# Routed tiles of two 64-slot parts with an expert each, computed in two column strips

### Which function is being tuned?

```python
x = x + tanh(g_xattn[0]) * attention(layernorm(x), ctx_512, ctx_512, Wc, bc)
h = layernorm(x)                                   # 2048 tokens x 512
routing = softmax(h @ gate_w.T)                    # 16 experts
topw, sel = top_k(routing, 2)
topw = topw / sum(topw)
combine = zeros((T, E)).at[arange(T)[:, None], sel].set(topw)
hmid = silu(einsum('th,eih->tei', h, w1)) * einsum('th,eih->tei', h, w3)   # inner width 128
hmid = hmid * combine[:, :, None]
moe_out = einsum('tei,ehi->th', hmid, w2)
shared = silu(h @ ws_gate.T) * (h @ ws_up.T) @ ws_down.T
x = x + tanh(g_ffn[0]) * (moe_out + sigmoid(h @ shared_gate_w.T) * shared)
```

### What was edited?

A tile of 128 slots is now made of two parts of 64 slots, and each part has an expert of its own. An expert's slots are rounded up to 64 and no longer to 128, so 40 tiles (4096/64 + 15 = 79 parts) hold every split. TensorE runs each part in its own column strip of 64 columns, for the up projection and for w2. The first part's weights are addressed by TensorE's register as before. The second part's weights are copied by ScalarE, which loads that expert's number into a register of its own, to a fixed place: w1 and w3 (128x1024) to one of two buffers in what was the part of xnT for the first 512 tokens, w2 (128x512) to one of two new buffers. The ring of gathered tiles has 3 places for 4, and hidT_parts moves to xnT. The router computes places in parts and finds the expert of 80 parts where it found that of 47 tiles.

```diff
@@ -26,7 +26,9 @@
 IC = IS // P
 TOPK = 2
 SPLIT_ORDER = (1, 0, 2, 3)
-NT = B * P * TOPK // P + E - 1
+PARTS = 2
+PW = P // PARTS
+NT = -(-(B * P * TOPK // PW + E - 1) // PARTS)
 EPS = 1e-5
 MACRO = 512
 NM = B * P // MACRO
...
@@ -164,7 +169,10 @@
 
         ws_parts = nc.alloc_sbuf_tensor_at("ws_parts", [P, 3, 2, DC, IS], F32R, offset=experts_at)
         x_parts = nc.alloc_sbuf_tensor_at("x_parts", [P, 2, DC, MACRO], F32R, offset=experts_at + 3 * 2 * DC * IS * 4)
-        hidT_parts = nc.alloc_sbuf_tensor_at("hidT_parts", [P, 2, 2, MACRO], F32R, offset=gathered_at)
+        xnT_later = nc.alloc_sbuf_tensor_at("xnT_later", [P, DC, B * P], F32R, offset=xnT_at)
+        hidT_parts = xnT_later[:, :, 0:MACRO].rearrange("p (i w) n -> p i w n", i=2)
+
+        w13_second = [xnT[:, :, u * 2 * I:(u + 1) * 2 * I] for u in range(2)]
 
         bank = [stack.enter_context(nc.psum_tensor(f"bank{i}", [P, 512], F32)) for i in range(8)]
         turn = [bank[4], bank[5]]
...
@@ -574,15 +584,20 @@
                     need(pe, hid_done, t - 2)
                     if t == 1:
                         need(pe, x1s_done, 1)
+                    need(pe, second_w13, t)
                     for c in range(DC):
-                        mm = pe.matmul(bank[4 + v][:, 0:2 * I], xgT[:, v, c * P:(c + 1) * P],
-                                       w13[:, bass.ds(expert[t - 1] * DC + c, 1), :], start=(c == 0), stop=(c == DC - 1))
+                        at = c * P + PW
+                        pe.matmul(bank[4 + v][0:PW, 0:2 * I], xgT[:, v, c * P:at],
+                                  w13[:, bass.ds(expert[t - 1] * DC + c, 1), :], start=(c == 0), stop=(c == DC - 1),
+                                  tile_position=(0, 0))
+                        mm = pe.matmul(bank[4 + v][PW:P, 0:2 * I], xgT[:, v, at:(c + 1) * P], w13_second[v][:, c, :],
+                                       start=(c == 0), stop=(c == DC - 1), tile_position=(0, PW))
                     mm.then_inc(up_done, 1)
                 if tile_has(t, 0):
                     need(pe, fetched[t % RING], t // RING * 16 + 16)
                     need(pe, xgT_saved, t - 1)
                     four_transposes(bank[u], gathered[:, t % RING, :]).then_inc(xgT_done, 1)
-                    expert[t] = pe.value_load(tile_expert[0:1, t:t + 1], min_val=0, max_val=E - 1)
+                    expert[t] = pe.value_load(part_expert[0:1, t * PARTS:t * PARTS + 1], min_val=0, max_val=E - 1)
                 if t == NT + 1:
 
                     shared_gate(1, 0)
...
@@ -591,8 +606,11 @@
                     need(pe, y_saved, t - 3)
                     if t < 4:
                         need(pe, x1s_done, t + 1)
-                    pe.matmul(bank[2 + u][:, :], hidT[:, u, :], w2[:, bass.ds(expert[t - 2], 1), :],
-                              start=True, stop=True).then_inc(y_done, 1)
+                    need(pe, second_w2, t - 1)
+                    pe.matmul(bank[2 + u][0:PW, :], hidT[:, u, 0:PW], w2[:, bass.ds(expert[t - 2], 1), :],
+                              start=True, stop=True, tile_position=(0, 0))
+                    pe.matmul(bank[2 + u][PW:P, :], hidT[:, u, PW:P], w2_second[:, u, :],
+                              start=True, stop=True, tile_position=(0, PW)).then_inc(y_done, 1)
 
             for t in range(NT + 2):
                 tile_step(t)
...
@@ -715,6 +733,13 @@
             for ic in range(1, IC):
                 silu_shared(0, ic)
 
+            act.wait_ge(experts_done, 1)
+            act.wait_ge(w13_loaded, 16)
+            act.wait_ge(w2_loaded, 16)
+            act.wait_ge(su_done, IC)
+            second = {}
+            w13_of = w13.rearrange("p (e c) n -> p e c n", e=E)
+
             def tile_step(t):
                 u, v = t % 2, 1 - t % 2
                 if tile_has(t, 1):
...
@@ -725,6 +750,14 @@
                     need(act, xgT_done, t + 1)
                     need(act, up_done, t - 1)
                     nc.scalar.activation(xgT[:, u, :], bank[u][:, :], ACT.Copy).then_inc(xgT_saved, 1)
+                    second[t] = act.value_load(part_expert[0:1, t * PARTS + 1:t * PARTS + 2], min_val=0, max_val=E - 1)
+                    need(act, up_done, t - 1)
+                    nc.scalar.activation(w13_second[u], w13_of[:, bass.ds(second[t], 1), :, :].rearrange("p a c n -> p (a c) n"),
+                                         ACT.Copy).then_inc(second_w13, 1)
+                if tile_has(t, 1):
+                    need(act, y_done, t - 2)
+                    nc.scalar.activation(w2_second[:, v, :], w2[:, bass.ds(second[t - 1], 1), :].rearrange("p a n -> p (a n)"),
+                                         ACT.Copy).then_inc(second_w2, 1)
 
             for t in range(NT + 2):
                 tile_step(t)
...
@@ -943,7 +976,7 @@
 
             dve.wait_ge(ranked, 1)
             then(nc.vector.tensor_reduce(count_e, bank[4][:, 0:B * E].rearrange("p (b e) -> p e b", b=B), AX.X, ALU.add))
-            then(nc.vector.tensor_scalar(tiles_e, count_e, 1.0 / P, (P - 1.0) / P - FLOOR, ALU.mult, ALU.add))
+            then(nc.vector.tensor_scalar(tiles_e, count_e, 1.0 / PW, (PW - 1.0) / PW - FLOOR_PART, ALU.mult, ALU.add))
             then(nc.vector.tensor_copy(tiles_int, tiles_e))
             then(nc.vector.tensor_copy(tiles_e, tiles_int))
             then(nc.vector.tensor_tensor(before.rearrange("p (a b) -> p a b", a=E), tri_e.rearrange("p (a b) -> p a b", a=E),
...
@@ -951,12 +984,13 @@
             then(nc.vector.tensor_reduce(start_e, before.rearrange("p (a b) -> p a b", a=E), AX.X, ALU.add))
             then(nc.vector.tensor_tensor(end_e, start_e, tiles_e, ALU.add))
 
-            then(nc.vector.tensor_scalar(place, bank[3][:, 0:B * E], 1.0 / P, -FLOOR, ALU.mult, ALU.add))
-            then(nc.vector.tensor_copy(full_int, place))
+            then(nc.vector.scalar_tensor_tensor(place.rearrange("p (b e) -> p b e", b=B),
+                                                start_e.unsqueeze(1).to_broadcast([P, B, E]), float(PW),
+                                                bank[3][:, 0:B * E].rearrange("p (b e) -> p b e", b=B), ALU.mult, ALU.add))
+            then(nc.vector.tensor_scalar(full_tiles, place, 1.0 / P, -FLOOR, ALU.mult, ALU.add))
+            then(nc.vector.tensor_copy(full_int, full_tiles))
             then(nc.vector.tensor_copy(full_tiles, full_int))
-            then(nc.vector.scalar_tensor_tensor(place, full_tiles, -1.0 * P, bank[3][:, 0:B * E], ALU.mult, ALU.add))
-            then(nc.vector.tensor_tensor(full_tiles.rearrange("p (b e) -> p b e", b=B), full_tiles.rearrange("p (b e) -> p b e", b=B),
-                                         start_e.unsqueeze(1).to_broadcast([P, B, E]), ALU.add))
+            then(nc.vector.scalar_tensor_tensor(place, full_tiles, -1.0 * P, place, ALU.mult, ALU.add))
             for table, result in ((place, slot_f), (full_tiles, tile_f)):
                 then(nc.vector.tensor_tensor(place_k, picked, table.unsqueeze(1).to_broadcast([P, TOPK, B * E]), ALU.mult))
                 then(nc.vector.tensor_reduce(result, place_k.rearrange("p k (b e) -> p k b e", b=B), AX.X, ALU.add))
...
@@ -977,11 +1011,11 @@
             hidden_shared(0, 2)
 
             then(nc.vector.tensor_tensor(passed.rearrange("p (t e) -> p t e", e=E),
-                                         end_e.unsqueeze(1).to_broadcast([P, NT, E]),
-                                         iota_t.unsqueeze(2).to_broadcast([P, NT, E]), ALU.is_le))
+                                         end_e.unsqueeze(1).to_broadcast([P, NT * PARTS, E]),
+                                         iota_s.unsqueeze(2).to_broadcast([P, NT * PARTS, E]), ALU.is_le))
             then(nc.vector.tensor_reduce(expert_f, passed.rearrange("p (t e) -> p t e", e=E), AX.X, ALU.add))
             then(nc.vector.tensor_scalar(expert_f, expert_f, E - 1.0, None, ALU.min))
-            nc.vector.tensor_copy(tile_expert[:, :], expert_f)
+            nc.vector.tensor_copy(part_expert[:, :], expert_f)
 
             dve.wait_ge(slots_done, 1)
             then(nc.vector.tensor_copy(token_f, bank[2][:, 0:NT]))
```

More of the change, by code:

```diff
@@ L36 @@
 STEPS = B + 7
-RING = 4
+RING = 3
 FLOOR = 0.5 - 0.5 / P
+FLOOR_PART = 0.5 - 0.5 / PW
 def need(eng, sem, value):
@@ L65, in flamingo_block @@
         xs = sb("xs", [P, B, D])
+        xnT_at = nc.sbuf_base
         xnT = sb("xnT", [P, DC, B * P])
@@ L75, in flamingo_block @@
         shared = sb("shared", [P, 4 * D])
-        gathered_at = nc.sbuf_base
         gathered = sb("gathered", [P, RING, D])
@@ L86, in flamingo_block @@
         slot_token = sb("slot_token", [P, NT], I32)
-        tile_expert = sb("tile_expert", [P, NT], I32)
+        part_expert = sb("part_expert", [P, NT * PARTS], I32)
+        w2_second = sb("w2_second", [P, 2, D])
         silu_c = sb("silu_c", [P, 2, I])
@@ L139, in flamingo_block @@
         place = own(B * E)
-        place_k = own(TOPK * B * E).rearrange("p (k n) -> p k n", k=TOPK)
```

(12 more changed lines are left out.)

### What did one profiled run look like?

How to read it: one execution, slowest core, us unless ns; L and a number is a source line. 1 busy time by engine, 2 the same in 40 slices (tenths; PEclk the granted TensorE clock), 3 DMA queues, 4 the chain that set the end, 5 groups by cost and what they waited for, 6 DMA issues and landing times.

```text
span 484.8 us, 8503 instructions
## 1 busy us (share of the span) xinstructions
PE 438.9 (91%) x2622; PEld 313.6 (65%) x2622; DVE 286.7 (59%) x659; ACT 209.6 (43%) x745; POOL 181.8 (38%) x206
## 2 busy tenths in 40 slices
PE   2179899899999897989999999999999999999997
PEld 2156566666656654443777777777777578888885
DVE  2558998998998835971333333333333677856513
ACT  1487998899799804000222222222222532212111
POOL 2267577667757500020233323332230077740000
PEclk9999999999999998999999999999999999999999
DMA  6616352233220107928345555455453258760202
GB/s 190 180 45 203 110 190 67 80 91 96 72 82 22 46 23 281 434 72 361 114 155 166 173 161 163 159 172 174 152 159 125 87 153 274 240 201 1 87 0 87
DMA packets 27529, 68.46 MB, mean 141 GB/s; under 512 B 5280, under 2 KB 5280, under 8 KB 27232
## 3 DMA queue, kind: packets, MB, share of 16 engines
q1 hardware_dynamic: 21168, 47.23, 27.5%
q0 software_dynamic: 6320, 20.71, 15.5%
HBM read 47.22 MB, written 20.71 MB: 140 GB/s over the span
## 4 chain that ended last, share of the span: by engine, by line
PE 72%; DVE 12%; ACT 8%; issue 4%; DMA 1%; SPq 1%; DVEq 0%; POOL 0%; ACTq 0%; POOLq 0%
PE bank L607 19%; PE bank L578 18%; PE bank L383 8%; PE bank L594 8%; ACT experts L666 6%; PE bank L424 5%; PE bank L492 3%; PE bank L441 3%; PE bank L476 2%; PE bank L429 2%; DVE experts L801 2%; PE bank L483 1%; DMA ws_down<-wc_t 1%; DVE experts L814 1%; DVE oT_parts L819 1%
## 5 line engine op out<-in xcount | busy, mean ns | idle before, releaser
L362 POOL DMA_INDIRECT gathered<-xn_dram,slot_token x47 | 44.6, 950 | 140.1 <-PE bank L383 106.2
L578 PE MATMUL bank<-experts,shared 128*128 x376 | 92.4, 389 | 1.0 <-ACT shared L727 1.0
L666 ACT ACTIVATE experts<-bank,experts 128x128 f32<-128x128 f32 x256 | 91.6, 418 | 3.5 <-DVE experts L801 3.5
L383 PE MATMUL bank<-ident,experts 128*128 128x128 f32 x384 | 60.3, 289 | 27.7 <-DVE experts L796 18.8
L578 PEld LDWEIGHTS bank<-experts,shared 128*128 128x128 f32 x376 | 67.6, 189 | 25.1 <-issue 17.8
L326 POOL TENSOR_TENSOR experts<-experts 128x512 f32<-128x512 f32 x64 | 66.0, 1040 | 40.7 <-DVE experts L808 40.7
L383 PEld LDWEIGHTS bank<-ident,experts 128*128 128x128 f32 x384 | 44.9, 145 | 49.0 <-DVE experts L796 22.2
L666 ACT ACTIVATION_READ_ACCUMULATOR experts<-bank,experts 128x1 f32 x256 | 66.3, 259 | 0.0
L607 PE MATMUL bank<-x_parts,ws_parts 128*128 128x512 f32 x264 | 61.7, 391 | 0.0
L723 ACT ACTIVATE silu_c<-bank 128x128 f32<-128x128 f32 x47 | 13.0, 277 | 102.2 <-PE bank L578 102.2
L607 PEld LDWEIGHTS bank<-x_parts,ws_parts 128*128 128x128 f32 x264 | 49.6, 188 | 10.7 <-issue 0.5
(11 more groups left out here) (131 smaller groups left out, 618.3 us busy)
## 6 DMA issues: line engine op xcount, KB each, us to landing
y_dram<-shared SPq DMA_DIRECT2D x47, 256.0 KB, 2.8
xs<-x SPq DMA_DIRECT2D x16, 256.0 KB, 3.2
experts<-keys_t SPq DMA_DIRECT2D x64, 64.0 KB, 1.9
xn_dram<-experts SPq DMA_DIRECT2D x16, 256.0 KB, 3.2
experts<-w_t SPq DMA_DIRECT2D x1, 4096.0 KB, 14.1
out<-xs SPq DMA_DIRECT2D x16, 256.0 KB, 2.9
ws_down<-wc_t SPq DMA_DIRECT2D x1, 1024.0 KB, 6.6
ws_gate<-wsg_t SPq DMA_DIRECT2D x1, 1024.0 KB, 5.5
```

The source lines that it names most:

```text
L362: pool.indirect_dma_start(gathered[:, t % RING, :], None, xn_dram, bass.IndirectOffsetOnAxis(ap=slot_token[:, t:t + 1].bitcast(U32), axis= ...
L383: last = pe.transpose(dst[:, c * P:(c + 1) * P], src[:, c * P:(c + 1) * P], ident[:, :])
L578: mm = pe.matmul(bank[4 + v][:, 0:2 * I], xgT[:, v, c * P:(c + 1) * P], w13[:, bass.ds(expert[t - 1] * DC + c, 1), :], start=(c == 0), sto ...
L666: last = nc.scalar.activation(probs[:, h * P:(h + 1) * P], bank[j][:, g * P:(g + 1) * P], ACT.Exp, bias=neg_max[:, h:h + 1], accum_out=row ...
```

### What were the times without the change?

| | before |
|---|---|
| median of 3 runs | 486.42 us (486.03 to 487.05) |
| profiled execution, its own time | 486.36 us |
| its span in the profile | 484.8 us |
| TensorE (PE) busy | 438.9 us, 91% of the span |
| VectorE (DVE) busy | 286.7 us, 59% |
| ScalarE (ACT) busy | 209.6 us, 43% |
| GpSimd (POOL) busy | 181.8 us, 38% |
| first transposes of the routed tiles | at 228.93 us |
| in 300 to 370 us: PE, DVE, ACT busy | 70.00, 25.95, 18.98 us |
| granted clock in 300 to 370 us | 1.00 |

### Did it help?

Change in run time: +6.9%.

The changed kernel took 520.65 us (median of 4 runs, 519.73 to 521.83) where the kernel before took 486.33 us (median of 4): a ratio of 1.0694, 95% interval 1.0664 to 1.0724. The profiled execution took 520.03 us, its span is 518.1 us, 33.3 us more than before.

A forecast was written before the change was run, and what follows sets the result against it. It took a loop through ScalarE to bound the routed tiles: 40 tiles at 4.45 us are 178 us where 47 at 3.21 us were 151, +27 us, giving 514 us, range 506 to 530.

The forecast's parts named there:

- this wait: Routed tiles: w13 copy stands behind the token copy in ScalarE's order, and the next up projection waits for it.
- The copy's size: Routed tiles, ScalarE: the 128x1024 w13 copy takes an estimated 1.05 us, between 616 ns at 512 elements and 1909 at 2048.
- the fit of the other one: Routed tiles, ScalarE: the w2 copy, about 0.62 us, fits under the next up projection.
- The pace: Routed tiles: time per tile rises from 3.21 us to 4.35 to 4.55 us.
- the copy's start and the register load: Routed tiles, ScalarE: starting the w13 copy and loading the expert's number add an estimated 0.1 to 0.3 us.
- The column strips should cost TensorE about nothing: Routed tiles, TensorE: strips run side by side, as four strips in attention do in 1.06 us in all; cost about nothing.
- the saving of seven tiles: Routed tiles: seven tiles fewer at 3.21 us each would save 22.5 us.
- the named other side: Routed tiles: w13 copy hidden, as in ScalarE's 2.18 us idle; pace stays 3.21 us, kernel about 464 us; faster given 5%.
- a loop of up projection, silu, token copy and next up projection through ScalarE: Routed tiles before the change: this one loop sets the 3.21 us pace, with matmuls 1.97 us and silu 0.28 us.
- a fall of the clock: Routed tiles, TensorE: idling over a microsecond per tile lowers its granted clock, kernel passes 550 us; held unlikely.
- the search for the experts of 80 parts: Router: the wider comparison that finds the experts adds perhaps half a microsecond.

### Why was the prediction right on the slowdown, and where its sizes missed?

**The cause.** The kernel got 34.3 us slower because ScalarE's copy of the second part's w1 and w3 (the w13 copy), 1.06 us per tile, stands between the token copy and the up projection (the matmuls with w1 and w3) of the same tile. With that copy taken one tile earlier and nothing else changed, the kernel took 487.97 us for 520.65, which is level with the kernel before (ratio 1.0014, 0.9998 to 1.0029). With the copy alone added to the kernel before, no strips, it took 546.33 us. So the place of the copy is worth 32.7 us, practically the whole loss. The prediction had named this wait, and had 514 us with a range of 506 to 530. What it missed is that the kernel only draws level without the copy's wait: the strips, which it put at nothing, use up what seven tiles fewer save.

**The copy's size and the fit of the other one held.** It had estimated 1.05 us for 128x1024 from the copies of 512 and 2048 elements; 1.057 us was measured. The w2 copy (0.61 us) does run under the up projection. The expert's number costs ScalarE almost nothing in the steady loop, as its copy starts 0.05 us after the token copy ends (305.06 to 305.11).

**The pace came out at its upper bound.** It was forecast at 4.35 to 4.55 us and summed with 4.45; it is 4.53. The loop term by term, before and after: up projection's start to the end of the token transposes 2.40 and 2.54, to the token copy's start 0.04 and 0.03, the token copy 0.60 and 0.60, then 0.05 and 1.06 for the new copy, and to the next up projection 0.17 and 0.25. The prediction allowed 0.1 to 0.3 us for the copy's start and the register load; they took 0.05 us, and the later start after the long copy 0.08 us more. The other 0.14 us are the changes between strips and full width, for which it had nothing: that its 0.1 to 0.3 us covered them is luck. Of the 6.6 us between 514 and 520.65, the pace makes 40 x 0.08 = 3.2 us, and most of the rest lies at the first tile and behind the last one.

**"The column strips should cost TensorE about nothing" was wrong.** It was read from matmuls of attention that run side by side, and for the matmuls themselves it holds: two 64-column strips side by side take 1.95 us where full width took 1.97. This agrees with the Trainium skill, TensorEngine Tiling (Array Packing), Key Properties, by which tiles run independently. But between strips and full-width transposes the array changes its shape four times per tile, and the weight load of the next shape is not taken ahead any more: before, it began 0.21 us ahead of the first token transpose, with the strips together with it. With the strips alone, 47 tiles took 510.74 us: +23.9 us, 0.52 us per tile. With TensorE's steps ordered so that two changes are left, and the load of the expert's number moved behind w2, it was 497.24 us, 0.22 us per tile above the kernel before. The same section of the Trainium skill says that a change of the tiling mode drains TensorE; the traces agree, with 0.08 to 0.15 us more in each step that holds a change here.

**So the saving of seven tiles was lost a second time.** The prediction counted 7 x 3.21 = 22.5 us for it. With the strips the pace is 3.73 us even with every copy hidden: 39 x 3.73 = 145.5 us from first to last up projection, where 46 x 3.21 = 147.7 before. The first tile takes back these 2 us: with the copy a tile earlier its up projection starts 2.41 us later than before. In the changed kernel this cost hardly shows, since TensorE waits for the copy anyway. It also fells the named other side, 464 us if the copy were hidden: it was hidden, and the time was 488 us.

**What bounds the kernel before was told by half.** The prediction gave the pace to a loop of up projection, silu, token copy and next up projection through ScalarE. The silu isn't in it: after the silu ScalarE idled 0.16 us until the token transposes were done, and only then copied. The loop is up projection, token transposes, token copy. And it isn't alone, TensorE's own work fills the pace as well: TensorE was busy 70.00 of 70 us at 3.21 us per tile, and the token copy ended only 0.17 us before the up projection, near the 0.15 us that a waiting up projection needs after it (230.19 to 230.34 at the first tile). Anything added to either shows at once: the strips alone cost 23.9 us, the copy alone 59.5 us.

**The start.** TensorE worked 0.72 us of the four before 232 us, where it had worked 2.91 us before the change, and its granted clock then fell to 0.50, the lower of its two levels (1.2 GHz), from 234 to 236 us: the first interval took 6.01 us for 4.53, 1.5 us more. The prediction held a fall of the clock for unlikely; it came once, at the first tile, and not in the loop, whose waits of 0.72 us left the clock at 1.00. Forty tiles at 4.53 us for 47 at 3.21 make +30.3 of the 33.3 us; the 1.5 us, 0.7 us by which the first transposes start later (229.59 for 228.93), and 0.5 us after the last up projection are nearly all of the rest. The prediction gave half a microsecond to the search for the experts of 80 parts, and no run shows that term: in the two kernels with the old search and the strips or the copy alone, the first transposes started as late, at 229.63 and 229.65.

### What carries over to other kernels?

Before a copy is given to an engine that is idle, look for what it stands behind in that engine's order and who waits for it: 1.06 us of copy on an engine with 2.18 us idle in a row per tile cost 32.7 us more in one place than one tile earlier, where no matmul of the steady loop waited for it. Ask for the earliest moment at which its source and its buffer are ready, and put it there. Column strips are worth their columns only if they save more than the changes of shape around them; put work of one shape together (with two changes per tile for four, and the register load out of the way, the strips alone took 497.24 us for 510.74).

### What did the runs show of the hardware?

- A step of TensorE with a change between full width and 64-column strips in it was 0.08 to 0.15 us longer than in full width, the next weight load starting with its matmul and not ahead of it; strips following strips cost nothing (1.78 us against 1.83).
- With a load of a number from SBUF into TensorE's register between the token transposes and the up projection, the weight load of the next matmul came after 0.37 us of idle time; with the register load moved behind the two w2 matmuls of about 1 us, after 0.17 us. That took the kernel from 506.92 to 497.24 us, 0.21 us per tile.
- An up projection that waited for ScalarE started 0.25 us after the end of a copy of 1024 elements in SBUF, and 0.15 us after one of 512 elements from PSUM. Why, the runs don't show.
- TensorE idled 2.29 us ahead of the first up projection and its granted clock then fell to 0.50 for over 2 us; it fell likewise after 1.97 us of idle time with the copy a tile earlier and 2.33 us with the copy alone, and stayed at 1.00 after 0.79 us in the kernel before and with the strips alone. Waits of 0.72 us in every 4.53 left it at 1.00.
